# A vision tower layer: query and key products by token tiles, value rests, third expert and class gate placed elsewhere on TensorE

## The diff under test

Attention: `values_rest(0)` is issued ahead of tile 1's turn instead of behind it. The twelve passes of `qk_first` for half 0 become 24 passes of 128 columns: keys and queries of tile 0, then queries and keys of tile 1, with a wait for each copy ahead of the products that read it. Feed-forward: two `keep_warm` matmuls behind tile 1's second turn are replaced by the tile 0 columns of the third expert's first products; its tile 0 rests come behind the gates, and its remaining columns where the whole was. The class token's gate goes to bank 5, with its rest on rows 64 to 127, and both first gate products come ahead of both rests. The exponential of the gates becomes two instructions, since it now reads two banks.

```diff
--- before.py
+++ after.py
@@ -198,7 +198,9 @@
                 return hidden_bank(NE - 2, 0)[:, 0:D]
             return Y_BANKS[e % 2][:, t * D:(t + 1) * D]
 
-        gate_bank = bank[1]
+        def gate_place(g):
+            return (bank[1], bank[1], bank[5])[g][:, g * NR:(g + 1) * NR]
+
         yc_bank, yc_last_bank = hidden_bank(NE - 3, 0), hidden_bank(NE - 3, 1)
 
         LOW, HIGH = slice(0, DR), slice(DR, P)
@@ -297,11 +299,12 @@
                 pe.transpose(dst[:, 0:P], xn[:, t, 0:P], ident[:])
                 pe.transpose(dst[:, P:2 * P], xn[:, t, P:2 * P], ident[:]).then_inc(done, 1)
 
-            def qk_first(jj, kind):
+            def qk_first(jj, kind, cols=slice(0, TP)):
                 half, j = divmod(jj, HH)
                 w = wqk[:, half, (2 * j + kind) * P:(2 * j + kind + 1) * P]
-                pe.matmul(pair_place(jj, kind), w, (x1, xv)[kind][:, 0, :],
-                          start=(PAIR_SIDE[jj] == 0 or jj == HH), stop=False, skip_group_check=True)
+                pe.matmul(pair_place(jj, kind)[:, cols], w, (x1, xv)[kind][:, 0, cols],
+                          start=((PAIR_SIDE[jj] == 0 or jj == HH) and cols.start == 0), stop=False,
+                          skip_group_check=True)
 
             def qk_rest(jj):
                 half, j = divmod(jj, HH)
@@ -408,19 +411,18 @@
 
             def gate_first(g):
                 x_a = x2[:, 0, g * P:(g + 1) * P] if g < NT else x2[:, 0, TP:TC].to_broadcast([P, P])
-                pe.matmul(gate_bank[:, g * NR:(g + 1) * NR], x_a, gate_a, start=(g == 0), stop=False,
-                          skip_group_check=True)
+                pe.matmul(gate_place(g), x_a, gate_a, start=(g != 1), stop=False, skip_group_check=True)
 
             def gate_rest(g):
-                x_d = x2[LOW, 1, g * P:(g + 1) * P] if g < NT else x2[LOW, 1, TP:TC].to_broadcast([DR, P])
-                return pe.matmul(gate_bank[:, g * NR:(g + 1) * NR], x_d, gate_d[LOW], start=False, stop=True,
-                                 skip_group_check=True)
+                rows = LOW if g < NT else HIGH
+                x_d = x2[rows, 1, g * P:(g + 1) * P] if g < NT else x2[rows, 1, TP:TC].to_broadcast([DR, P])
+                return pe.matmul(gate_place(g), x_d, gate_d[rows], start=False, stop=True, skip_group_check=True)
 
             def down(e):
                 pe.wait_ge(f_prod, e + 1)
                 if e == 0:
                     pe.wait_ge(d_w2, 16)
-                    pe.wait_ge(gate_exp, 1)
+                    pe.wait_ge(gate_exp, 2)
                 if e >= 2:
                     pe.wait_ge(y_kept, NT * (e - 1))
                 for t in range(NT):
@@ -473,20 +475,25 @@
             pe.wait_ge(d_wv[0], 16)
             pe.wait_ge(xv_kept, 1)
             values_first(0)
-            pe.wait_ge(xn1, 2)
-            turn(turned(1), 1, x1_turned)
             pe.wait_ge(d_wv[1], 16)
             pe.wait_ge(xv_kept, 2)
             values_rest(0)
-
+            pe.wait_ge(xn1, 2)
+            turn(turned(1), 1, x1_turned)
+
+            tile_0, tile_1 = slice(0, P), slice(P, TP)
             pe.wait_ge(d_qk[0], 16)
+            for jj in range(HH):
+                qk_first(jj, 1, tile_0)
+            pe.wait_ge(x1_kept, 1)
+            for jj in range(HH):
+                qk_first(jj, 0, tile_0)
             pe.wait_ge(x1_kept, 2)
-            qk_first(0, 0)
+            for jj in range(HH):
+                qk_first(jj, 0, tile_1)
             pe.wait_ge(xv_kept, 4)
-            qk_first(0, 1)
-            for jj in range(1, HH):
-                for kind in range(2):
-                    qk_first(jj, kind)
+            for jj in range(HH):
+                qk_first(jj, 1, tile_1)
             pe.wait_ge(d_qk[1], 16)
             for jj in range(HH):
                 qk_rest(jj)
@@ -564,19 +571,20 @@
             pe.wait_ge(c_out_kept, 3)
             pe.wait_ge(xn2, 2)
             turn(turned_2(1), 1, x2_turned)
-            keep_warm(2, bank[0])
+            hidden_first(2, early)
             pe.wait_ge(x2_kept, 2)
             gate_first(1)
-            gate_rest(1)
             pe.wait_ge(c_col2_kept, 1)
             gate_first(2)
+            gate_rest(1).then_inc(gate_done, 1)
             gate_rest(2).then_inc(gate_done, 1)
+            hidden_rest(2, early, False)
             for e in range(2):
                 hidden_first(e, late)
             for e in range(2):
                 hidden_rest(e, late, True)
-            hidden_first(2, slice(0, TC))
-            hidden_rest(2, slice(0, TC), True)
+            hidden_first(2, late)
+            hidden_rest(2, late, True)
             down(0)
             pe.wait_ge(d_ffn[1], 16)
             hidden((3, 4))
@@ -691,9 +699,10 @@
             keep_x2(0)
             repeat_h1(1)
             keep_x2(1)
-            act.wait_ge(gate_done, 1)
-            nc.scalar.activation(g_exp[:].rearrange("p g c -> p (g c)"), gate_bank[:, 0:NG * NR], ACT.Exp, scale=-1.0
-                                 ).then_inc(gate_exp, 1)
+            act.wait_ge(gate_done, 2)
+            nc.scalar.activation(g_exp[:, 0:NT, :].rearrange("p g c -> p (g c)"), bank[1][:, 0:NT * NR], ACT.Exp,
+                                 scale=-1.0).then_inc(gate_exp, 1)
+            nc.scalar.activation(g_exp[:, NT, :], gate_place(NT), ACT.Exp, scale=-1.0).then_inc(gate_exp, 1)
             nc.scalar.activation(unused[:], c_mv[0:1, 0:1], ACT.Silu)
             for e in range(NE):
                 silu_of(e)
@@ -811,7 +820,7 @@
                 pairs = g_s[:].rearrange("p t (a b) -> p t a b", b=2)
                 best = g_best[:, :, 0:NR]
 
-                dve.wait_ge(gate_exp, 1)
+                dve.wait_ge(gate_exp, 2)
                 step(nc.vector.tensor_scalar(g_sc[:], g_exp[:], 1.0, None, ALU.add))
                 step(nc.vector.reciprocal(g_sc[:], g_sc[:]))
                 step(nc.vector.tensor_tensor(g_s[:], g_sc[:], gbias.unsqueeze(1).to_broadcast([P, NG, NR]), ALU.add))
```

## The program it belongs to

```python
h = tok(x)                                     # 16x16 patches of 3 channels, 768 -> D=192, 64 a image
h = concat([cls_tok, h], axis=1)               # 65 tokens an image
h = h + attn(layernorm(h))                     # 12 heads of 64, causal, softmax over 65 keys
h = h + ffn(layernorm(h))

def ffn(x2):                                   # 8 experts of width 128, and a shared one
    scores = sigmoid(x2 @ gate_weight.T)
    s = scores + gate_bias
    # best 2 of 4 groups by their sums, then the best 2 experts within them
    w = take(scores, idx); w = w / (w.sum(-1) + 1e-06)
    h = silu(x2 @ w1_e) * (x2 @ w3_e)          # for every expert e
    y = sum_e cw[:, e] * (h_e @ w2_e)
    z = (silu(x2 @ sw1.T) * (x2 @ sw3.T)) @ sw2.T
    return y + z
```

## Where the time went without the edit

| | us |
|---|---|
| time, median of 2 runs | 69.11 (69.07 to 69.16) |
| profiled execution, its own time | 69.13 |
| span of the slowest core in it | 67.3 (cores 66.2 to 67.3) |
| TensorE busy | 61.5 (91%) |
| VectorE busy | 39.2 (58%) |
| ScalarE busy | 18.5 (28%) |
| TensorE's share of the chain of waits | 72% |

### Its profile

One profiled execution on the slowest core, in us unless ns is written; L12 is line 12 of the kernel. 1 busy time (PEld: TensorE's weight loads), 2 busy tenths in 40 slices (PEclk: granted clock), 3 DMA queues, 4 the chain that ended last, 5 costly groups with the idle time before them and its releaser, 6 DMA issues.

```text
span 67.3 us, 1397 instructions; the slowest of 8 cores (66.2 to 67.3 us)
## 1 busy us (share of the span) xinstructions
PE 61.5 (91%) x531; PEld 43.8 (65%) x531; DVE 39.2 (58%) x124; ACT 18.5 (28%) x49; POOL 8.4 (12%) x30
## 2 busy tenths in 40 slices
PE   5988869889999999998999999999999999999930
PEld 2326467536867975856878869696777959775520
DVE  1045115444939799999955658044984906528850
ACT  0700002525015048239542130266204012040100
POOL 5623003070009100000000306000000000000000
PEclk9999999999999999999999999999999999999999
DMA  0698999999999993000000000000000000000003
GB/s 0 136 312 213 256 297 322 286 324 340 340 322 323 353 336 116 16 10 0 0 0 10 0 0 0 0 0 0 0 0 0 10 0 0 0 5 0 0 4 115
DMA packets 3184, 7.48 MB, mean 111 GB/s; under 512 B 485, under 2 KB 1642, under 8 KB 3178
## 3 DMA queue, kind: packets, MB, share of 16 engines
q1 hardware_dynamic: 3032, 7.30, 34.9%
q10 hardware_dynamic: 146, 0.10, 0.6%
HBM read 7.20 MB, written 0.20 MB: 110 GB/s over the span
## 4 chain that ended last, share of the span: by engine, by line
PE 72%; DMA 11%; DVE 8%; issue 2%; POOL 2%; SPq 1%; DVEq 0%
PE bank L390 13%; DMA first<-w_and_x 11%; PE bank L427 10%; PE bank L303 9%; PE bank L395 8%; PE bank L383 7%; PE bank L309 4%; PE bank L374 2%; PE bank L338 2%; PE bank L329 2%; PE bank L363 2%; PE bank L290 2%; DVE s L741 2%; POOL mv L246 2%; DVE smax L739 2%
## 5 line engine op out<-in xcount | busy, mean ns | idle before, releaser
L390 PE MATMUL bank<-x,wffn 128*128 128x257 f32 (+2 forms) x44 | 9.1, 348 | 0.1
L390 PEld LDWEIGHTS bank<-x,wffn 128*128 128x128 f32 x44 | 7.1, 190 | 1.3 <-issue 0.6
L427 PE MATMUL bank<-w,hid 128*128 128x192 f32 x36 | 7.5, 343 | 0.0
L286 PE MATMUL bank<-const-bfloat16-1.0 128*128 128x512 bf16 x19 | 6.5, 464 | 0.8 <-PEq L1012 0.8
L427 PEld LDWEIGHTS bank<-w,hid 128*128 128x128 f32 x36 | 5.7, 189 | 2.0 <-issue 1.7
L846 DVE SCALAR_TENSOR_TENSOR acc<-bank,cw,acc 128x192 f32<-128x192 f32 x16 | 5.9, 411 | 1.8 <-PE bank L427 1.8
L835 DVE TENSOR_TENSOR hid<-bank,silu 128x257 f32<-128x257 f32 x9 | 3.8, 421 | 4.7 <-ACT silu L654 4.7
L654 ACT ACTIVATE silu<-bank 128x257 f32<-128x257 f32 x9 | 3.3, 380 | 11.1 <-PE bank L395 11.0
L395 PE MATMUL bank<-x,wffn 64*128 64x257 f32 (+2 forms) x44 | 5.5, 367 | 0.0
L246 POOL TENSOR_TENSOR mv<-mv,power 128x1 f32<-128x1 f32 x4 | 2.2, 550 | 24.5 <-DVE mv L717 24.5
L383 PE MATMUL bank<-wo,z 128*128 128x192 f32 x24 | 4.9, 340 | 0.4 <-DVE z L785 0.2
(11 more groups left out here) (123 smaller groups left out, 96.9 us busy)
## 6 DMA issues: line engine op xcount, KB each, us to landing
wffn<-w_ffn SPq DMA_DIRECT2D x3, 576.0 KB, 12.9
first<-w_and_x SPq DMA_DIRECT2D x3, 320.0 KB, 5.6
w<-w SPq DMA_DIRECT2D x1, 864.0 KB, 16.5
wqk<-w_qk SPq DMA_DIRECT2D x2, 384.0 KB, 9.3
wv_t<-w_v_turned SPq DMA_DIRECT2D x1, 576.0 KB, 8.7
wo<-w_o SPq DMA_DIRECT2D x1, 576.0 KB, 10.8
pixels<-x SPq DMA_DIRECT2D x2, 192.0 KB, 7.4
wv<-w_v SPq DMA_DIRECT2D x1, 384.0 KB, 8.5
```

Of the source, the lines that this page charges most:

```text
L286: pe.matmul(dst[:], warm, nc.const_aps.tensor(1.0, [P, 512], BF16), start=True, stop=True)
L390: pe.matmul(hidden_bank(e, n)[:, cols], wffn[:, e, n * P:(n + 1) * P], x2[:, 0, cols], start=True, stop=False, skip_group_check=True)
L427: mm = pe.matmul(y_place(e, t), hid[:, e, t * P:(t + 1) * P], w2[:, e, :], start=True, stop=True)
```

## Forecast, written ahead of the run

The prediction took TensorE to carry the chain of waits in both changed stretches. Gains of 0.55 and 0.8 us sum to 1.35, less 0.05 for lost slack, giving 67.8 us, range 67.3 to 68.6.

## Measured

Faster: a run takes 1.3% less time than it did.

The changed kernel takes 67.96 us (median of 11 runs, 67.78 to 68.51) where the kernel before, on the same chips, takes 68.96 us: a ratio of 0.9865, 95% interval 0.9834 to 0.9896, so 0.93 us faster (0.72 to 1.14). Ratios and the gains worked out from them go by fast runs alone and differ a little from the difference of the medians. The profiled execution took 67.78 us, with a span of 66.0 us on its slowest core (65.5 to 66.0).

The account below looks back on a forecast made before the run.

Parts of the forecast that it names:

- value rests in the pause ahead of tile 1's turn, tile 0 products behind it: 0.55 us.: Tile 1's turn: value rests fill 14.3 to 15.1 us, turn about 0.2 late, tile 0 products follow; gain about 0.55 us.
- splitting is nearly free: Half 0's query and key passes: halved passes cost about 0.11 us each instead of 0.22, so the split costs almost nothing.
- What the prediction had implied by giving one gain for both halves: Around tile 1's turn: one gain of about 0.55 us for rests ahead and split products together, none given separately.
- all that follows should be kept: Behind the attention stretch, up to 28.6 us, everything hangs on TensorE, so the gain of about 0.55 us should be kept.
- feed-forward part, net 0.8 us.: Around tile 1's second turn: gates 1.3 to 0.8-0.9 us, third expert's products shorter, early rests 0.25 again; net gain about 0.8.
- Silu and routing come no later.: Behind the gates: despite a second exponential, 0.2 us, Silu and routing come no later; down products should find their inputs.
- The other side: Value rests' weights only around 15.0 us lose 0.25; routing or Silu gating the down products loses the second gain: about 69.4 us.

## Looking back

### Why the prediction was right in direction and too high in its gain

The forecast was 67.8 us (67.3 to 68.6), a gain of 1.3 us. Measured were 67.96 us and, against the kernel before on the same chips, 0.93 us (ratio 0.9865, 0.9834 to 0.9896). That the time came closer than the gain is luck: the kernel before took 68.96 us there, and the forecast had started from 69.11. The main cause of the gain is the one that was named: TensorE carries the chain of waits in both stretches, and work moved into its pauses. From the first value product to the first query and key rest it went from 5.76 to 5.38 us, from tile 1's gates to the first down product from 4.70 to 3.99, on every core. The feed-forward part alone made the kernel 0.67 us faster (ratio 0.9903), so it carries most of the time.

- *Step "value rests in the pause ahead of tile 1's turn, tile 0 products behind it: 0.55 us."* The mechanism was right, the size was not: 0.37. TensorE took up the rests 1.49 us after the first value product and not the expected 1.3; no wait shows there, and that the change from full-row to half-row passes takes the difference was not tested by itself. The turn came 0.58 us later than before in that count, not the expected 0.2, though the prediction's own times (rests until 15.1, turn so far at 14.71) made it 0.4. From the first value product to the first query and key product it is 2.50 us where it was 2.97, so 0.47 gained.
- *Step "splitting is nearly free."* The split costs 0.09 to 0.10 us: with the queries and keys by tiles alone, the rests still behind the turn, the stretch took 5.85 us for 5.76. The prediction put nothing down for it; 0.47 less 0.10 is the 0.37.
- *What the prediction had implied by giving one gain for both halves* is confirmed: with the rests ahead and the products at their whole width the kernel was slower by 0.36 us (ratio 1.0052), since TensorE then waited for the copies of the turned tile (0.55 us for the first one, 0.17 for the next). The tiles give it tile 0's work to do there.
- *Step "all that follows should be kept."* This is the second that failed. The kernel with the attention part alone saved 0.37 us in its stretch on all cores, and 0.15 us in time (ratio 0.9978, 0.9946 to 1.001). In its profile three of eight cores lost 0.20 to 0.76 us behind the stretch; in the full change's profile three lost 0.18 to 0.40. (The full change's time alone does not show the loss: its two stretches gave 1.08 us, which lies within the interval of its gain, 0.72 to 1.14.) The losses have two sources. One is the second half's query and key weights, which landed 0.20 and 0.35 us late for two cores of the full change. The other is TensorE's own instructions: it stopped behind the 38th of 48 independent matmuls on five of 16 cores, for 0.2 to 0.8 us, and went on 1.25 to 1.48 us after the end of a 16 KB packet of its instruction queue. This is the 216th weight load of its program, and the stop stood behind that load in the other kernels too. The twelve added passes had moved it from behind the second scores, where VectorE carries the chain and a pause costs nothing, to inside them, where TensorE carries it. In the attention part with 2.0 MB of later weights issued only at about 21 us, the packet came earlier in the one profile taken and the pause was gone on all eight cores, while the same late loads in the kernel before changed nothing (ratio 0.9991).
- *Step "feed-forward part, net 0.8 us."* It is 0.71. The gates alone give 0.40 (4.30 us for 4.70) and the third expert's split 0.31 (4.39). The prediction's own terms add up to more than its 0.8: gates 1.34 to about 0.85, late products 1.06 to 0.55, late rests 0.64 to 0.4, less 0.25 for the early rests, is about 0.99. In the chain of waits the gates took 0.93, the late products 0.64, the late rests 0.42 and the early rests 0.32, which makes 0.73. So the gates, the late products and the early rests each came 0.07 to 0.09 us dearer than forecast.
- *"Silu and routing come no later."* Right: from the first down product to the last sum it is 17.49 to 17.50 us with and without the change.
- *The other side* (value rests' weights only at 15 us) did not come: no core of any profile waited for them.

Open is how much of the median the instruction pauses cost. The attention part took 0.9978 with its loads as they were and 0.9969 with late ones, each against the kernel before, and these intervals overlap. Open too is what sets the start of the instruction packet. With 16 tiny matmuls more at the start it came 5 us earlier on all cores; with the queries and keys by tiles and nothing else changed it started at 22.1 to 22.3 us on four cores and at 24.4 to 24.8 on the others; no core paused in either. With the kernel before and late loads it ended as late as 27.52 us on one core. So the late loads are not shown to be what brought it forward.

### What to carry to other kernels

Moving work into a pause pays only if what it had covered has other work to stand in for it: here the rests ahead alone cost 0.36 us, the tiles alone 0.09, and both together gained 0.37. Put matmuls of the same row mode side by side, full rows with full rows and half rows with half rows on both halves, since each change of mode shows in the chain (four alternating gate steps 1.34 us; grouped, with the half-row steps side by side, 0.93). Where a change lets an engine reach a place earlier on a program of many small instructions, compare the distance between fixed places on all cores, and look for gaps that no semaphore explains: a gain on the chain can be lost to loads that were just in time, of weights or of the instructions themselves. More instructions early in the program also move the place where the next block of them is needed.

### What the hardware showed that I had not expected

TensorE can wait for its instructions. The first 16 KB packet took 0.9 to 1.7 us, and where TensorE had stopped inside the scores it went on 1.25 to 1.48 us behind the packet's end. In the kernel before the first packets started between 24.0 and 25.6 us, when the weight loads run out (the DMA engines are busy for 0.96 to 1.00 of the time from 12 to 18.7 us, and for 0.70 to 0.73 from there to 28.5). The Trainium skill ("Runtime: NRT & Kernel Launch", section "Instruction fetch mechanics") says that the sequencer fetches 16 KiB blocks by a DMA queue of its own while it runs the current one, and that the cost is mostly hidden. The trace agrees on the size of the block; the cost was not hidden on five of 16 cores here, up to 0.8 us.

The stop stands behind the 216th weight load of the program wherever it shows: behind the 38th matmul of the second scores with the narrow passes (five cores of the full change and of the attention part alone), and, in kernels with twelve passes fewer ahead of it, behind the second of the value products that follow the scores (three cores). One of these is core 7 of the kernel before with its loads issued late, where the packet ended only at 27.52 us (timeline):

```profile
27.61 0.87 PE L331 MATMUL bank<-k,q 64*64 64x65 f32 x48
28.31 0.66 PE L376 MATMUL bank<-pt,v 64*64 64x64 f32 x24
```

There the 217th load came 0.87 us after the packet's end, so the distance from the packet's end to the restart is not one fixed time. In the chain of waits of the kernel before VectorE carries the time from 28.6 us on, so a delay of TensorE of about 0.1 us there costs nothing: that core's later distances are those of the others.
